# Softmax shift on TensorE, shorter latent attention, copies moved to ScalarE, and a merged first load in a transformer block

**Profile.** One profiled execution on the slowest core, in us unless ns is written; L12 is line 12 of the kernel. 1 busy time (PEld: TensorE's weight loads), 2 busy tenths in 40 slices (PEclk: granted clock), 3 DMA queues, 4 the chain that ended last, 5 costly groups with the idle time before them and its releaser, 6 DMA issues.

```text
span 209.8 us, 5651 instructions
## 1 busy us (share of the span) xinstructions
PE 181.5 (87%) x1997; PEld 151.8 (72%) x1997; DVE 163.5 (78%) x448; ACT 161.1 (77%) x314; POOL 165.7 (79%) x162
## 2 busy tenths in 40 slices
PE   0876985776799999999999999999999979999960
PEld 0434754564688777989778987889989969889850
DVE  2179899998789899999988899989686586254663
ACT  2483268775479999987999896988999888899550
POOL 7048579987849899999899897999999999964211
PEclk9997999999589999999999999999999999999996
DMA  4980050010001000000000002000000010001011
GB/s 128 366 326 2 0 151 4 3 52 3 0 0 55 5 3 0 3 3 2 5 3 0 3 3 77 3 0 3 5 3 3 2 28 3 27 3 30 25 28 50
DMA packets 6481, 7.38 MB, mean 35 GB/s; under 512 B 688, under 2 KB 5168, under 8 KB 6192
## 3 DMA queue, kind: packets, MB, share of 16 engines
q1 hardware_dynamic: 6448, 6.93, 10.2%
HBM read 5.88 MB, written 1.05 MB: 33 GB/s over the span
## 4 chain that ended last, share of the span: by engine, by line
PE 49%; POOL 14%; issue 6%; DVE 6%; ACT 2%; DMA 1%; POOLq 0%; DVEq 0%; ACTq 0%
PE ring L1153 17%; PE ring L1157 10%; PE ring L1169 6%; POOL h_lo L536 6%; PE side L1107 3%; PE lscores_ps L1081 3%; PE scores_ps L1061 3%; POOL prT L551 3%; POOL rs L523 2%; PE side L1121 2%; PE side L1139 2%; POOL pr L558 1%; DVE fin L971 1%; POOL x L571 1%; DVE vx L769 1%
## 5 line engine op out<-in xcount | busy, mean ns | idle before, releaser
L536 POOL TENSOR_TENSOR h_lo<-hf,h_hi 128x512 fp32r<-128x512 f32 x42 | 53.7, 1287 | 9.7 <-ACT h_hi L658 9.4
L1153 PE MATMUL ring<-h_hi,w_hi 128*128 128x256 f32 x288 | 49.2, 291 | 1.6 <-ACT h_hi L658 1.3
L551 POOL TENSOR_TENSOR prT<-pT,cst 128x512 f32<-128x512 f32 x32 | 40.7, 1282 | 2.7 <-DVE pT L868 2.0
L1153 PEld LDWEIGHTS ring<-h_hi,w_hi 128*128 128x128 f32 x288 | 38.9, 188 | 4.8 <-ACT h_hi L658 1.7
L1157 PE MATMUL ring<-h_lo,w_hi 128*128 128x256 f32 x216 | 37.7, 280 | 0.2 <-POOL h_lo L536 0.2
L680 ACT ACTIVATE hf<-ring,sc 128x256 f32<-128x256 f32 x64 | 27.3, 473 | 9.6 <-PE ring L1169 9.4
L658 ACT ACTIVATE h_hi<-hf 128x512 fp32r<-128x512 f32 x48 | 30.0, 629 | 1.8 <-DVE hf L930 1.3
L1157 PEld LDWEIGHTS ring<-h_lo,w_hi 128*128 128x128 f32 x216 | 30.6, 188 | 0.8 <-DVE h_lo L938 0.4
L523 POOL TENSOR_TENSOR rs<-ve,negh 128x1 f32<-128x1 f32 (+1 forms) x24 | 14.5, 610 | 12.9 <-DVE ve L966 10.0
L1061 PE MATMUL scores_ps<-kc,qa 64*128 64x128 f32 x256 | 19.6, 294 | 1.6 <-ACT th L627 1.6
L529 POOL TENSOR_TENSOR w_lo<-hf,w_hi 128x2048 fp32r<-128x2048 f32 (+2 forms) x4 | 12.8, 3207 | 10.2 <-ACT w_hi L701 10.2
(11 more groups left out here) (99 smaller groups left out, 429.1 us busy)
## 6 DMA issues: line engine op xcount, KB each, us to landing
hf<-ffn_w SPq DMA_DIRECT2D x2, 1024.0 KB, 8.5
xT<-x_cols SPq DMA_DIRECT2D x4, 256.0 KB, 4.7
xr<-x_rows SPq DMA_DIRECT2D x4, 256.0 KB, 4.1
out<-fin SPq DMA_DIRECT2D x8, 128.0 KB, 2.0
hf<-ffn_w SPq DMA_DIRECT2D x1, 512.0 KB, 5.5
wp<-proj_w SPq DMA_DIRECT2D x1, 384.0 KB, 5.1
cst<-consts SPq DMA_DIRECT2D x1, 293.0 KB, 5.5
hf<-ffn_w SPq DMA_DIRECT2D x1, 256.0 KB, 2.9
```

The source lines that it names most:

```text
L536: pool.tensor_tensor(h_lo[stage][:, c, x], hf[stage][:, c, x], h_hi[stage][:, c, x].bitcast(F32), ALU.subtract).then_inc(sem(f"lo{stage}_r ...
L551: pool.tensor_tensor(prT[t % 2][:, :, :, h, :].rearrange("p c b q -> p (c b) q"), pT[t % 2][:, :, :, :].rearrange("p c b q -> p (c b) q"), ...
L1153: pe.matmul(o, w_hi[w][:, c], hi[k], start=(start and k == 0), stop=False, skip_group_check=True)
```

**Old kernel.**

| | before |
|---|---|
| median of 3 runs | 211.04 us (210.32 to 212.86) |
| the profiled execution: its time | 211.69 us |
| the profiled execution: its span in the trace | 209.8 us |
| mean granted TensorE clock | 0.966 |

**Reference program.**

```python
# local: 16 heads of 8, each query sees the 32 keys up to itself
sc = einsum('bhnid,bhnjd->bhnij', Qb, Kw) / sqrt(8)
p = softmax(where(mask, sc, -inf)); local = einsum('bhnij,bhnjd->bhnid', p, Vw)
# latent: 8 heads of 8; chunk = 1024 // 64 = 16 tokens
GK, GV = pool(x @ wgk), pool(x @ wgv)               # mean of each chunk
lmask = arange(64)[None, :] <= (arange(1024) // 16)[:, None]
lp = softmax(where(lmask, GQ @ GK.T / sqrt(8), -inf)); rem = (lp @ GV) @ r_out_w
out = (sigmoid(Q . gate_local) * local + sigmoid(Q . gate_remote) * rem) @ w_out
x = layernorm(x + out)
h = silu(x @ w1.T * s1) * (x @ w2.T * s2)           # 128 -> 512
h = gelu(h @ h1.T * sh1); h = gelu(h @ h2.T * sh2)  # 512 -> 512
x = layernorm(x + h @ w3.T * s3)                    # 512 -> 128
```

**Patch.**

- Latent attention of a tile runs over 8, 16, ... 64 latents instead of 32 or 64, and its mask is one product of 64 columns instead of four; parts of lpr that the transpose reads beyond are kept zero by GpSimd (lzero).
- The row maximum is written negated as float32r, and TensorE adds it to the scores in PSUM with an identity (step shift); the exponential reads PSUM. The subtraction on VectorE goes.
- ScalarE makes the two masked key copies, and the four masked copies vx out of one VectorE transpose of 128x512 (vt); before, VectorE made one key product of 128x1024 and four transposes of 32x512.
- GpSimd writes both halves of prT with one instruction of 128x1024.
- TensorE branches on the flag once: its list behind the flag stands in the program twice, and the branch chooses one. Before, each closing group had its branch.
- x columns of group 0, wq, wk and three small constants come with one first load (776 of 1,416 columns of head); nine TensorE products of zeros, 512 columns each in bfloat16, precede the list.
- The order lists of the engines are new.

```diff
-LATW = NL + 2 * (S // W - 1)
+CL = P // CHUNK
+LATW = BPT * CL
+WARM = 9
 def latents(t):
-    return GL * ((t // GT) % GPB + 1)
+    return CL * (t % TPB + 1)
+def latent_blocks(t):
+    return -(-latents(t) // 32)
...
-            sp.dma_start(wp[:, 0:1, :], proj_w[:, 0:1, :]).then_inc(sem("wq_in"), 16)
-            load_x_cols(0)
-            sp.dma_start(wp[:, 1:7, :], proj_w[:, 1:7, :]).then_inc(sem("wp_in"), 16)
+            sp.dma_start(first[:, 0:H_FIRST], head[:, 0:H_FIRST]).then_inc(sem("xT_in0"), 16)
+            sp.dma_start(first[:, H_FIRST:H_END], head[:, H_FIRST:H_END]).then_inc(sem("wp_in"), 16)
...
# GpSimd
+            pool.memset(idle[:, :], 0.0).then_inc(sem("idle_set"), 1)
-                pool.memset(vx[i][:, :, :, :, :], 0.0).then_inc(sem("vx_zero"), 1)
+                pool.memset(lpr[i][:, :, :, :], 0.0).then_inc(sem("lpr_zero"), 1)
-            def part(t, h):
+            def part(t):
-                m = cst[:, (C_PREV, C_CUR)[h]:(C_PREV, C_CUR)[h] + W].unsqueeze(1).to_broadcast([P, NC * BPT, W])
-                pool.tensor_tensor(prT[t % 2][:, :, :, h, :].rearrange("p c b q -> p (c b) q"),
-                                   pT[t % 2][:, :, :, :].rearrange("p c b q -> p (c b) q"), m, ALU.mult).then_inc(sem("prT_ready"), 1)
+                shape = [P, NC * BPT, 2, W]
+                m = cst[:, C_PREV:C_PREV + 2 * W].rearrange("p (h q) -> p h q", h=2).unsqueeze(1).to_broadcast(shape)
+                pool.tensor_tensor(prT[t % 2][:, :, :, :, :].rearrange("p c b h q -> p (c b) h q"),
+                                   pT[t % 2][:, :, :, :].rearrange("p c b q -> p (c b) q").unsqueeze(2).to_broadcast(shape), m,
+                                   ALU.mult).then_inc(sem("prT_ready"), 1)
+            def latent_zero(t):
+                pool.wait_ge(sem("lprT_ready"), t - 1)
+                pool.memset(lpr[t % 2][:, :, :, latents(t):NL], 0.0).then_inc(sem("lpr_zero"), 1)
...
# ScalarE
+                elif name == "k":
+                    for c in range(2):
+                        act.activation(kc[:, c, 1:1 + GN // W, 1:1 + W], bank(("k", g))[:, :].rearrange("p (b j) -> p b j", j=W), ACT.Copy,
+                                       scale=first[:, H_KM + c:H_KM + c + 1]).then_inc(sem("kc_ready"), 1)
+                elif name == "vx":
+                    act.wait_ge(sem("vt_ready"), g + 1)
+                    for a in range(NA):
+                        act.activation(vx[g % 2][:, :, :, a, :], vt[:, :, :, :], ACT.Copy,
+                                       scale=cst[:, C_ONE + HD * a:C_ONE + HD * a + 1]).then_inc(sem("vx_ready"), 1)
...
             def exp(t):
-                act.wait_ge(sem("sub_ready"), t + 1)
-                flat = pr[t % 2][:, :, :, :, :].rearrange("p x b y j -> p (x b y j)")
-                act.activation(flat, flat, ACT.Exp).then_inc(sem("exp_ready"), 1)
+                act.wait_ge(sem("shift_done"), t + 1)
+                if t >= 2:
+                    act.wait_ge(sem("pT_ready"), t - 1)
+                act.activation(pr[t % 2][:, :, :, :, :].rearrange("p x b y j -> p (x b y) j"),
+                               scores_ps[:, :, :].rearrange("p k (r x) -> p (k r) x", x=2 * W)[:, :, W:2 * W], ACT.Exp).then_inc(sem("exp_ready"), 1)
...
# VectorE
-                dve.tensor_reduce(mx[:, :], local, AX.X, ALU.max).then_inc(sem("max_ready"), 1)
-            def subtract(t):
-                dve.tensor_tensor(pr[t % 2][:, :, :, :, :].rearrange("p x b y j -> p (x b y) j"), local,
-                                  mx[:, :].unsqueeze(2).to_broadcast([P, BPT * NC, W]), ALU.subtract).then_inc(sem("sub_ready"), 1)
+                dve.tensor_reduce(mx[:, :], local, AX.X, ALU.max, negate=True).then_inc(sem("max_ready"), 1)
-                    for a in range(NA):
-                        r = slice(32 * a, 32 * a + 32)
-                        dve.transpose(vx[g % 2][r, :, :, a, :],
-                                      bank(("v", g))[r, :].rearrange("p (b c d) -> p b c d", c=NC, d=HD)).then_inc(sem("vx_ready"), 1)
+                    dve.transpose(vt[:, :, :, :].rearrange("p b c d -> p b (c d)"),
+                                  bank(("v", g))[:, :].rearrange("p (b x) -> p b x", x=W)).then_inc(sem("vt_ready"), 1)
...
# TensorE
             def scores(t):
                     pe.wait_ge(sem("th_ready"), t)
+                    pe.wait_ge(sem("exp_ready"), t)
+            def shift(t):
+                pe.wait_ge(sem("max_ready"), t + 1)
+                for k in range(2):
+                    m = mx[:, 8 * k:8 * k + 8].unsqueeze(2).to_broadcast([P, 2 * NC, W])
+                    mm = pe.matmul(scores_ps[:, k, :].rearrange("p (r h j) -> p r h j", h=2, j=W)[:, :, 1, :], ident_r[:, :], m,
+                                   start=False, stop=True, skip_group_check=True)
+                mm.then_inc(sem("shift_done"), 1)
-                for b in range(BPT):
-                    u = 2 * (S // W - 1) - 2 * ((t % TPB) * BPT + b)
-                    m = maskb[:, 64 + u:64 + u + n].unsqueeze(1).to_broadcast([P, LC, n])
-                    pe.matmul(lscores_ps[:, b, :, 0:n], idb[:, :], m, start=(b == 0), stop=False, skip_group_check=True)
+                m = maskb[:, 64:64 + LATW].rearrange("p (b l) -> p b l", l=CL).unsqueeze(2).to_broadcast([P, BPT, LC, CL])
+                pe.matmul(lscores_ps[:, :, :, n - CL:n], idb[:, :], m, start=True, stop=False, skip_group_check=True)
...
             def close(outs, w, hi, lo):
-                with pe.If(general[0] != 0):
+                if exact:
...
-            pe.wait_ge(sem("wq_in"), 16)
+            pe.wait_ge(sem("idle_set"), 1)
+            for _ in range(WARM):
+                pe.matmul(ring[0][:, :], idle[:, :], idle[:, :].unsqueeze(1).to_broadcast([P, 4, 128]), start=True, stop=True)
-            for kind, *at in work_of("PE"):
+            split = 1 + list(work_of("PE")).index(("flag", 0))
+            exact = False
+            for kind, *at in islice(work_of("PE"), split):
                 do[kind](*at)
+            with pe.If(general[0] == 0):
+                for kind, *at in islice(work_of("PE"), split, None):
+                    do[kind](*at)
+            exact = True
+            with pe.If(general[0] != 0):
+                for kind, *at in islice(work_of("PE"), split, None):
+                    do[kind](*at)
```

More of the change, by code:

```diff
@@ L30 @@
 from contextlib import ExitStack
+from itertools import islice
 import numpy as np
@@ L86 @@
 C_CM = C_ONE + 32
[L87 to L90, removed]
+C_END = C_CM + NC
+H_W = GN
+H_KM = H_W + 2 * 128
+H_GM = H_KM + 2
+H_AM = H_GM + 2
+H_FIRST = H_AM + NA
+H_END = H_FIRST + 5 * 128
 def latents(t):
-    return GL * ((t // GT) % GPB + 1)
+    return CL * (t % TPB + 1)
+def latent_blocks(t):
+    return -(-latents(t) // 32)
 def constants():
@@ L108, in constants @@
     c[:, C_WIN0:C_WIN0 + W - 1] = NEG
-    u = np.arange(LATW) - 2 * (S // W - 1)
-    c[:, C_LAT:C_LAT + LATW] = np.where(u[None] <= (q[:, None] // CHUNK), 0.0, NEG)
+    b, u = np.divmod(np.arange(LATW), CL)
+    c[:, C_LAT:C_LAT + LATW] = np.where(u[None] <= 2 * b[None] + q[:, None] // CHUNK, 0.0, NEG)
     cols = np.arange(P)
@@ L115, in constants, with lanes @@
     c[:, C_CM:C_CM + NC] = QK_SCALE * ((q // HD)[:, None] == np.arange(NC)[None])
-    c[:, C_GM:C_GM + 2] = (a % 2)[:, None] == np.arange(2)[None]
-    c[:, C_KM:C_KM + 2] = QK_SCALE * c[:, C_GM:C_GM + 2]
-    c[:, C_AM:C_AM + NA] = (q // HD)[:, None] == np.arange(NA)[None]
+    return c
+def lanes():
+    p = np.arange(P)
+    c = np.zeros((P, H_FIRST - H_KM), np.float32)
+    c[:, H_GM - H_KM:H_GM - H_KM + 2] = (p // 32 % 2)[:, None] == np.arange(2)[None]
+    c[:, 0:2] = QK_SCALE * c[:, H_GM - H_KM:H_GM - H_KM + 2]
+    c[:, H_AM - H_KM:] = (p % 32 // HD)[:, None] == np.arange(NA)[None]
     return c
@@ L285, in work_of, with seq_block @@
     return [tuple(int(x) if x.isdigit() else x for x in item.split(".")) for item in ORDER[engine].split()]
-def seq_block(nc, x_rows, x_cols, proj_w, gates_w, r_out_w, out_w, ffn_w0, ffn_w1, ffn_w2, ffn_w3, scales, consts, out):
+def seq_block(nc, x_rows, x_cols, head, gates_w, r_out_w, out_w, ffn_w0, ffn_w1, ffn_w2, ffn_w3, scales, consts, out):
     ffn_w = (ffn_w0, ffn_w1, ffn_w2, ffn_w3)
@@ L315, in seq_block @@
         cst = sb("cst", [P, C_END])
-        xT = [sb(f"xT{i}", [P, GN]) for i in range(2)]
+        first = sb("first", [P, H_END])
+        xT = [first[:, 0:GN], sb("xT1", [P, GN])[:, :]]
         xr = [sb(f"xr{i}", [P, GT, D]) for i in range(2)]
-        wp = sb("wp", [P, 7, 128])
         gw = sb("gw", [P, 2])
@@ L332, in seq_block @@
         warm = sb("warm", [P, 2])
+        idle = sb("idle", [P, 128], BF16)
         negh = sb("negh", [P, FT])
@@ L337, in seq_block @@
         kc = sb("kc", [P, 2, GN // W + 1, 1 + W])
+        vt = sb("vt", [P, GN // W, NC, HD])
         vx = [sb(f"vx{i}", [P, GN // W, NC, NA, HD]) for i in range(2)]
@@ L343, in seq_block @@
```

(114 more changed lines are left out.)

**Effect.** Faster: a run takes 3.6% less time than it did.

| | before | after |
|---|---|---|
| median (runs) | 211.63 us (4) | 205.27 us (202.59 to 208.12, 4) |
| ratio of after to before | | 0.964, 95% interval 0.958 to 0.970 |
| profiled execution: time, span | 211.69, 209.8 us | 202.59, 200.7 us |
| mean granted TensorE clock | 0.966 | 0.981 |

By the ratio the change gains 7.6 us of 211.

A forecast was written before the change was run, and what follows sets the result against it. VectorE was taken to set the pace before 60 us and TensorE to bound the kernel after, with ScalarE close behind. 211.0 less 2.5 (start) less 6.5 (VectorE's relief) gave 202 us, range 195.5 to 208.

The forecast's parts named there:

- The zeros should have TensorE at its full rate when the load lands; I count 2.5 us: Start: group 0's projections need some 3 us less at full rate; 2.5 us counted, as the first load is 20% larger.
- VectorE loses 13.4 us ahead of 60 us; I count half: 12 to 60 us: VectorE sheds subtraction 4.7, vx transposes 4.3, key copies 2.4, latent work 2; half counted, 6.5 us gained.
- After 60 us little changes: Behind 60 us TensorE is full, so VectorE's further relief frees nothing; no gain counted there.
- The term for TensorE: After 60 us: mask product and shorter latent scores save about 0.3 us a tile; the shift products cost about as much.
- About five table loads fewer: ScalarE after 60 us: the new order saves about five table loads of 1.28 us, against some 15 us of added copies.
- Branches: 0: TensorE's branches: the trace shows no gap between matmuls, so a gain of 0 was counted.
- The other side: Exponentials wait in TensorE's full queue, ScalarE gets 10 us more copies after 60 us; both stall, 215 us; slower given 0.08.

**Why the prediction was right in direction and place, and which steps missed.**

The forecast was 202 us (a gain of 9); by the ratio of 0.964 the gain is 7.6 us, and the median 205.27 us. The direction, the place and most of the size held; one of its two terms came out right by luck, and the rule behind the other failed.

- **Main cause.** The gain is 2.9 us of start and some 4.7 us of attention that runs ahead before 60 us because VectorE was relieved and all order lists were made to fit. The first term was measured in the kernel before (ratio 0.986 with the new start alone) and not in the changed kernel, so the split is an estimate and the second term is the rest. Both halves of the second are needed: with VectorE's subtraction and copies put back under the new lists the kernel took 222.3 us (ratio 1.053), and with the relief, except the subtraction, under the lists of before it took 230.7 us (1.088). By the traces nine tiles have their scores at 60 us instead of seven, and TensorE has 10.9 us less work left (128.8 against 139.7), of which some 6.1 us were done earlier and some 4.7 us are saved altogether, the shift counted in, as it no longer runs at half rate in between (granted clock 0.66 from 50 to 60 us before, 1.00 after); it idles 1.8 us more behind 60 us. The clock is a part of how the relief pays and no gain of the start: with the new start alone its mean stayed at 0.966, and with the start kept and VectorE's work put back it fell to 0.68 from 20 to 30 us.
- **"The zeros should have TensorE at its full rate when the load lands; I count 2.5 us": the size nearly right, the cause wrong.** Without the zeros the changed kernel took 203.5 us, the same within its interval (0.966 against 0.964). The projections are indeed at half rate then, but start 0.75 us earlier, and the first scores come only 0.56 us later. What moved the start is mostly the load: I charged it for being 20% larger, while it landed at 4.04 us instead of 5.96, and even without the zeros the first scores came 2.6 us earlier than before (10.55 against 13.15). That 2.9 us measured lie so near the 2.5 forecast is luck. The load is issued at 0.72 us, where x followed wq at 1.17; why it also takes 1.5 us less from issue to landing no run shows.
- **"VectorE loses 13.4 us ahead of 60 us; I count half": the step that failed is the equal worth of each us.** The forecast priced all of VectorE's relief at half, 6.5 us; the part of the gain that the start does not account for is some 4.7. With the subtraction alone put back (10.8 us of work in the whole kernel) the time rose by 3.5 us; with the copies alone put back (12.8 us of work), by 12.3 us: 0.3 us against nearly 1 us for each us of work, both net of what TensorE or ScalarE got back. The copies stand at the head of each group: next to their own length they hold the keys for the scores (a wait of 2.70 us in one place) and a PSUM bank for the next projection (1.76 us). The subtraction is merely traded for a trip through TensorE. What the sum left out altogether is the order: with the old lists and 14 us less on VectorE the kernel was 8.8% slower than before, with ScalarE's copies on the chain that ended last.
- **"After 60 us little changes": held as far as the traces show.** TensorE is busy 29.49 of 30 us from 60 to 90 us, against 29.66 before, and VectorE's relief there (24.49 against 28.55) adds nothing to it; no run takes the relief behind 60 us by itself. The term for TensorE was somewhat mis-sized: I had the shift cost what the mask and the shorter latent scores save. The savings are 3.6 us by the sums of their records (mask products 5.4 to 3.2, latent products 14.2 to 12.8). The shift's records sum to 8.0 us, but each pair overlaps what follows it:

```profile
12.84 0.46 PE L1107 MATMUL scores_ps<-mx,ident_r 128*128 128x256 f32 x2
13.14 0.20 PE L1122 MATMUL lscores_ps<-maskb,idb 128*128 128x64 bf16 x1
```

  From the start of the pair to the next product it is 0.30 us, by which sixteen tiles cost 4.8 us, an estimate. So this term lies between 1 and 4 us and not at nothing. TensorE's sum without the zeros fell all the same, from 181.5 to 176.8 us, since it spends less time at half rate.
- **"About five table loads fewer": held**, 24 against 29.
- **"Branches: 0": held.** With one branch for each closing group again the kernel took 203.5 us (0.965).
- **The other side**, exponentials queueing behind TensorE's list, did not come, but it is real: under the old lists with the shift, TensorE waited 14.7 us for maxima and the kernel took 253.2 us. Without the shift the same old lists gave 230.7 us, so the shift cost 22.9 us there and gained 3.5 under the new lists. It was the new lists that kept the stall off, which the forecast did not look at.

Open: the shares of the shorter latent part and of the joint product were not measured by themselves, nor what the earlier load is worth in the changed kernel. The runs with the old lists show one placement of the new steps, chosen by hand; a better one may cost less than 18.6 us. The same holds for the runs that put VectorE's work back under the new lists: 3.5, 12.3 and 18.7 us are prices of one placement each, in lists that were made without these steps. What the new lists do for the kernel before by themselves was not measured.

**What to carry to other kernels.**

When engines work through fixed, hand-ordered lists, a relief of one engine and the order belong together: price a moved step by what waits for its end and by which queue it now stands in, and expect nothing (or a loss) from moving it while the lists stay. Steps at the head of a group, whose end opens scores and frees a PSUM bank, were worth about three times as much per us, net of what the other engine got back, as a step in the middle of a tile's chain. Before paying for a warm-up, see whether its products end ahead of the data: here nine of them held the first real product 0.75 us past the landing of its data, the first scores came only 0.56 us earlier, and the time did not change.

**What the runs showed of the hardware.**

**GpSimd holds small VectorE instructions.** The factor, 128x16 out of two SBUF operands, takes 0.17 us when GpSimd is idle, but its mean rose from 0.304 us to 0.524 us over the change, 3.5 us in all. After, the slowest in VectorE's timeline, with GpSimd's beside it:

```profile
72.85 1.82 DVE L880 SCALAR_TENSOR_TENSOR fac<-th,rden 128x16 f32<-128x16 f32 x1
```

```profile
72.27 2.37 POOL L578 TENSOR_TENSOR prT<-pT,cst 128x1024 f32<-128x1024 f32 x1
```

Both end at 74.6 us. Before, with products of 512 elements, the longest factor took 1.14 us; under a weight split of 4.5 us it took 2.93 us, in the kernel with the relief but without the shift, under the lists of before. Six of the sixteen factors after took over 0.5 us and three before, and each of the nine ended within 0.05 us of the end of a GpSimd product or difference of two SBUF tensors. Two of the six stood beside the joint product, three beside remainders of activations and one beside the latent factor's product, so it is as much the new order as the longer instruction that raised the mean. Beside GpSimd's scaling of one tensor (x, 0.8 us) the factor took 0.15 to 0.27 us. A longer GpSimd instruction, even where it saves GpSimd time, can lengthen the worst hold of its neighbour. Beside the joint product at 72.27 us the residual sum (at 72.29 us, one of its operands in PSUM, 0.23 us) and a row sum (at 72.59, one operand, 0.29 us) ran unheld. The Trainium skill, "GPSIMD Engine Reference", section 1 (Specifications), states that GpSimd's SBUF interfaces are shared with VectorE, with contention for VectorE instructions that have two SBUF inputs; the trace agrees for these instructions.

**TensorE's rate at the start.** The profile grants a clock of 1.00 in the first 10 us of every kernel here, yet without the zeros four records took 3.75 us, and behind them 2.14: the durations show the lower of the two levels, 1.2 GHz instead of 2.4, where the granted clock does not. The Trainium skill, "TensorE: Matmul & The Clock Gate", Part 1, calls 1.2 GHz the default that activity lifts; the two timelines agree. Later the granted clock shows it too: 0.66 from 50 to 60 us before, behind 20 us in which TensorE was 53% and 78% busy, and 1.00 after, where it was 94% and 86% busy in the same 20 us.
